# A convolution read out of PSUM, step sizes folded into the mixing matrix, and a norm applied by ScalarE, in a two-layer kernel

### What does this kernel compute?

```python
zxbcdt = u @ W_in.T                      # z 512 | xBC 640 | dt 4
dt = softplus(dt + dt_bias)
xBC = silu(causal_depthwise_conv(xBC, taps=4) + b_conv)
x, Bm, Cm = split(xBC, [512, 64, 64])
x_scaled = x * dt;  A_dt = -exp(A_log) * dt
Y = Y_diag + Y_off                       # state-space scan over chunks
#   Y_diag[l] = sum_{s<=l} (C[l].B[s]) * exp(sum of A_dt over s+1..l) * x_scaled[s]
#   state     = decay * state + sum_s B[s] * exp(sum of A_dt over s+1..end) * x_scaled[s]
g = (Y + x * D) * silu(z)
y = g * rsqrt(mean(g * g) + 1e-5) * norm_w
x = layernorm(x + y @ W_out.T)
```

### What does the change do?

Three banks now carry the projections (`lane_a`, `lane_b`, `lane_c`); the x transposes share a bank with the off-diagonal product. The copy into `raw` goes, and the three taps of the convolution read the projection in PSUM. The three columns that need the previous group's end get their terms from GpSimd (`halo_terms`, five small operations for each group) and one narrow addition. The step size dt enters the mixing matrix and, with the end decay, a weighted B for each head, so that `xsd` and `xdc` go, and the state update becomes four products of 128 columns instead of one of 512. The layer norm is applied by ScalarE with a bias that GpSimd forms. The fifth convolution moves from slot 3 part 0 to slot 2 part 1, and `decay_sums` moves behind the segment sums.

```diff
+        lane_a, lane_b, lane_c = bank[3], bank[1], bank[0]
+        T_LANE = (lane_b, lane_a)
+        XBC_LANE = (lane_b, lane_a, lane_c, lane_b, lane_a)
+        Z_LANE = (lane_c, lane_b, lane_b, lane_c)
+        SEG_LANE = (lane_c, lane_a, lane_b, lane_c)
 # GpSimd
+            def halo_terms(n, b):
+                ...
+                pool.tensor_tensor(hfix[:, b], tail[:, b], weight[0], ALU.mult).then_inc(c_fix, 1)
+                pool.tensor_tensor(hpart[:, 0, :, 0:2], tail[:, b, :, 1:3], weight[1], ALU.mult).then_inc(c_fix, 1)
+                pool.tensor_tensor(hpart[:, 1, :, 0:1], tail[:, b, :, 2:3], weight[2], ALU.mult).then_inc(c_fix, 1)
+                ...
+            def state_weight(n, b):
+                pool.wait_ge(c_e, NT * (n + 1))
+                pool.tensor_tensor(dw[:, b], dtv[:, b], ee[:, :, :, P - 1], ALU.mult).then_inc(c_dw, 1)
             def inv_std_chunk(k, c):
                 ...
+                pool.tensor_tensor(nmr[:, c:c + 1], wide_i[:, 0:1], mv[:, c, 0:1], ALU.subtract).then_inc(c_ln3r, 1)
+                pool.wait_ge(c_ln3r, 4 * k + 3)
+                pool.tensor_tensor(nmr[:, c:c + 1], nmr[:, c:c + 1], rstd[:, c:c + 1], ALU.mult).then_inc(c_ln3r, 1)
             def step(s, b, i, nxt):
                 ...
-                    pool.tensor_tensor(xsd[:, u], xtk[:, u], dtv[:, b, c].unsqueeze(2).broadcast_to([P, HEADS, HEADDIM]),
-                                       ALU.mult).then_inc(c_xsd, 1)
-                    ...
-                    pool.tensor_tensor(xdc[:, u], xsd[:, u], ee[:, c, :, P - 1:P].broadcast_to([P, HEADS, HEADDIM]),
-                                       ALU.mult).then_inc(c_xdc, 1)
+                    if nxt and c == 0:
+                        halo_terms(nxt[0], nxt[1])
 # ScalarE
             def xbc_in(n, b, j, place=None, in_xc=False):
-                copy(raw[:, j, TAPS - 1:], src[:])
+                act.wait_ge(c_fix, FIX * (n + 1))
+                copy(tail[:, b, j], src[:, TOK - TAPS + 1:])
                 act.activation(xc[:, b, j] if in_xc else acc[:, j % 2], src[:], ACT.Identity, bias=cb[:, j:j + 1],
                                scale=cw[:, j, TAPS - 1:TAPS]).then_inc(c_xin, 1)
+            def ln3_apply(k, c):
+                act.wait_ge(c_ln3r, 4 * k + 4)
+                act.activation(y3[:, c], y3[:, c], ACT.Identity, bias=nmr[:, c:c + 1],
+                               scale=rstd[:, c:c + 1]).then_inc(c_x3, 1)
 # VectorE
             def conv(n, b, j, in_xc=False, in_early=False):
+                dve.tensor_tensor(sums[:, 0:TAPS - 1], sums[:, 0:TAPS - 1], hfix[:, b, j], ALU.add).then_inc(c_cv, 1)
                 for tap in range(TAPS - 1):
-                    dve.scalar_tensor_tensor(sums, raw[:, j, tap:tap + TOK], cw[:, j, tap:tap + 1], sums, ALU.mult, ALU.add).then_inc(c_cv, 1)
+                    late = TAPS - 1 - tap
+                    dve.wait_ge(c_cv, TAPS * (XB * n + j) + tap + 1)
+                    dve.scalar_tensor_tensor(sums[:, late:], src[:, 0:TOK - late], cw[:, j, tap:tap + 1], sums[:, late:],
+                                             ALU.mult, ALU.add).then_inc(c_cv, 1)
             def project(slot, nxt, part):
-                    conv(n, b, {(1, 0): 1, (1, 1): 2, (2, 0): 3, (3, 0): 4}[slot, part])
+                    conv(n, b, {(1, 0): 1, (1, 1): 2, (2, 0): 3, (2, 1): 4}[slot, part])
             def step(s, b, i, nxt):
-                    dve.tensor_tensor(gm[:, u], small[:, P:2 * P], upto[:], ALU.mult).then_inc(c_gm, 1)
-                    dve.tensor_copy(btk[:, u], small[:, 0:D_STATE]).then_inc(c_btk, 1)
+                    dve.tensor_tensor(small[:, P:2 * P], small[:, P:2 * P], upto[:], ALU.mult).then_inc(c_gm, 1)
+                    dve.tensor_tensor(bw[:, u], small[:, 0:D_STATE].unsqueeze(1).broadcast_to([P, HEADS, D_STATE]),
+                                      dw[:, b, c].unsqueeze(2).broadcast_to([P, HEADS, D_STATE]), ALU.mult).then_inc(c_bw, 1)
                     ...
-                    dve.tensor_tensor(mm_[:, u], ee[:, c], gm[:, u].unsqueeze(1).broadcast_to([P, HEADS, P]),
-                                      ALU.mult).then_inc(c_m, 1)
+                    for h in range(HEADS):
+                        m = dve.scalar_tensor_tensor(mm_[:, u, h], ee[:, c, h], dtv[:, b, c, h:h + 1], small[:, P:2 * P],
+                                                     ALU.mult, ALU.mult)
+                    m.then_inc(c_m, 1)
                     ...
-                        ln3_apply(k - 2, (c - 2) % NT)
 # TensorE
             def step(s, b, i, nxt):
-                    pe.wait_ge(c_xdc, k + 1)
-                    pe.wait_ge(c_btk, k + 1 + 1)
-                    pe.matmul(ps_ds[0:D_STATE, :], btk[:, u], xdc[:, u].rearrange("p h d -> p (h d)"),
-                              start=True, stop=True).then_inc(c_ds, 1)
+                    pe.wait_ge(c_xtk, k + 1 + 1)
+                    pe.wait_ge(c_bw, k + 1 + 1)
+                    for h in range(HEADS):
+                        mm = pe.matmul(ps_ds[0:D_STATE, h * HEADDIM:(h + 1) * HEADDIM], bw[:, u, h], xtk[:, u, h],
+                                       start=True, stop=True)
+                    mm.then_inc(c_ds, 1)
```

More of the change, by code:

```diff
@@ L36 @@
 DT_STEPS = 11
-DT0, XBC0, Z0, ACS0, SEG0 = 2, 3, 8, 10, 11
+FIX = 5
 RES = 4
@@ L63, in build @@
         ps_gate, ps_up, ps_down, ps_t = bank[0:2], bank[2:4], bank[4:6], bank[6:8]
-        small, ps_x, ps_y, ps_yoff, ps_ds, ps_g = bank[2:8]
-        def ring(i):
-            return bank[i % 2]
+        small, ps_y, ps_yoff, ps_ds, ps_g = bank[2], bank[4], bank[5], bank[6], bank[7]
+        ps_x = ps_yoff
+        lane_a, lane_b, lane_c = bank[3], bank[1], bank[0]
+        T_LANE = (lane_b, lane_a)
+        DT_LANE = lane_c
+        XBC_LANE = (lane_b, lane_a, lane_c, lane_b, lane_a)
+        Z_LANE = (lane_c, lane_b, lane_b, lane_c)
+        SEG_LANE = (lane_c, lane_a, lane_b, lane_c)
+        ACS_LANE = lane_a
         X2_AT, XBC_AT = 6, 9
@@ L97, in build @@
         nw = sb("nw", [P, HEADS], F32)
+        tail = sb("tail", [P, BATCH, XB, TAPS - 1], F32)
+        hfix = sb("hfix", [P, BATCH, XB, TAPS - 1], F32)
+        hpart = sb("hpart", [P, 2, XB, TAPS - 1], F32)
         win_h = sb("win_h", [P, KT, D_IN], F32R)
@@ L114, in build @@
         mvb = sb("mvb", [P, NT, 2], F32)
+        nmr = sb("nmr", [P, NT], F32)
         veb = sb("veb", [P, NT], F32)
@@ L297, in build @@
         c_xin = sem("xbc_copied")
-        c_halo = sem("halo_copied")
+        c_fix = sem("halo_terms")
         c_cv = sem("conv_steps")
@@ L304, in build @@
         c_tr = sem("x_token_major")
-        c_btk = sem("b_tok_ready")
+        c_bw = sem("b_weighted_ready")
         c_G = sem("cb_done")
         c_gm = sem("cb_masked")
+        c_dw = sem("state_weight_ready")
         c_m = sem("mixing_ready")
         c_xtk = sem("x_tok_ready")
-        c_xsd = sem("x_dt_ready")
-        c_xdc = sem("x_decayed_ready")
         c_xd = sem("x_skip_ready")
@@ L334, in build @@
         c_w1r = sem("mlp1_piece_loaded")
-        c_init = sem("ssm_memory_cleared")
+        c_init = sem("conv_tail_cleared")
         d_x = sem("x3_loaded")
@@ L550, in _ @@
             inv_std(GROUPS - 2, mvb, veb, rstdb, s_ln2, s_ln2r)
-            pool.wait_ge(c_xbc, 1)
-            pool.memset(raw[:, :, 0:TAPS - 1], 0.0).then_inc(c_halo, 1)
+            def halo_terms(n, b):
+                if not isinstance(n, int) or n > 1:
+                    pool.wait_ge(c_xin, XB * (n - 1))
+                weight = [cw[:, :, tap:tap + 1].broadcast_to([P, XB, TAPS - 1 - tap]) for tap in range(TAPS - 1)]
+                pool.tensor_tensor(hfix[:, b], tail[:, b], weight[0], ALU.mult).then_inc(c_fix, 1)
+                pool.tensor_tensor(hpart[:, 0, :, 0:2], tail[:, b, :, 1:3], weight[1], ALU.mult).then_inc(c_fix, 1)
+                pool.tensor_tensor(hpart[:, 1, :, 0:1], tail[:, b, :, 2:3], weight[2], ALU.mult).then_inc(c_fix, 1)
+                pool.wait_ge(c_fix, FIX * n + 2)
+                pool.tensor_tensor(hfix[:, b, :, 0:2], hfix[:, b, :, 0:2], hpart[:, 0, :, 0:2], ALU.add).then_inc(c_fix, 1)
+                pool.wait_ge(c_fix, FIX * n + 4)
+                pool.tensor_tensor(hfix[:, b, :, 0:1], hfix[:, b, :, 0:1], hpart[:, 1, :, 0:1], ALU.add).then_inc(c_fix, 1)
+            pool.memset(tail[:], 0.0).then_inc(c_init, 1)
+            pool.wait_ge(c_init, 1)
+            halo_terms(0, 0)
             inv_std(GROUPS - 1, mvb, veb, rstdb, s_ln2, s_ln2r)
-            pool.wait_ge(s_down, GROUPS)
-            pool.memset(tail[:], 0.0).then_inc(c_init, 1)
             def masked_decay(n, t):
@@ L607, in step @@
                         masked_decay(nxt[0], 3)
+                    if nxt and c == 3:
+                        state_weight(nxt[0], nxt[1])
                     if c == 3:
@@ L614, in _ @@
                 masked_decay(0, t)
+            state_weight(0, 0)
             pool.wait_ge(s_x2, NT * GROUPS)
@@ L771, in z_silu @@
```

(84 more changed lines are left out.)

51 lines of the change are left out of this document (18 added, 33 removed).

### What does the profiler show before the change?

The page is one execution under the profiler, slowest core; times in us unless marked ns, Lnnn a source line. Parts: engine busy times, 40 slices in busy tenths (PEclk is TensorE's granted clock), DMA queues, the critical chain, the costliest instruction groups (busy, mean ns, idle before and its releaser), DMA issues. The chain is left out here.

```text
span 1399.5 us, 20257 instructions
## 1 busy us (share of the span) xinstructions
PE 1288.1 (92%) x7032; PEld 1048.9 (75%) x7032; DVE 959.6 (69%) x1630; ACT 613.2 (44%) x1108; POOL 547.5 (39%) x521
## 2 busy tenths in 40 slices
PE   6699999999999999998998988989989799999994
PEld 6577888888888888887665655656656688888884
DVE  3487635444445453436688888788797799999997
ACT  3243323232323232335757657656663444444431
POOL 1254200000000000001476576575676457677765
PEclk9899999999999999999999999998999899999997
DMA  5122001010100000000010010010110100000000
GB/s 181 45 77 94 31 1 30 1 31 0 31 1 30 0 15 30 8 8 11 16 34 24 27 34 15 26 41 7 34 41 8 46 1 30 30 30 30 30 16 30
DMA packets 30392, 41.27 MB, mean 29 GB/s; under 512 B 2433, under 2 KB 22913, under 8 KB 30209
## 3 DMA queue, kind: packets, MB, share of 16 engines
q1 hardware_dynamic: 30336, 40.53, 8.8%
HBM read 27.94 MB, written 12.58 MB: 29 GB/s over the span
## 5 line engine op out<-in xcount | busy, mean ns | idle before, releaser
L1047 DVE TENSOR_TENSOR hb<-gl,bank 128x512 f32<-128x512 f32 x128 | 88.0, 687 | 199.0 <-PE bank L46 196.4
L657 ACT ACTIVATE hh<-hb 128x512 fp32r<-128x512 f32 x128 | 80.9, 632 | 182.5 <-DVE hb L1047 182.5
L696 ACT ACTIVATE gl<-bank 128x512 f32<-128x512 f32 x128 | 76.6, 598 | 179.5 <-PE bank L46 179.4
L1010 DVE TENSOR_TENSOR hl<-hb,hh 128x512 fp32r<-128x512 f32 x128 | 95.9, 749 | 84.5 <-ACT hh L657 84.5
L524 POOL TENSOR_TENSOR veb<-mvb,eps 128x4 f32<-128x4 f32 x8 | 1.8, 230 | 349.9 <-DVE mvb L1027 349.9
L1139 DVE SCALAR_TENSOR_TENSOR acc<-raw,cw,acc 128x512 f32<-128x512 f32 x108 | 110.6, 1024 | 19.1 <-ACT acc L761 16.5
L44 PE MATMUL bank<-xt_l,w_h 128*128 128x512 f32 x256 | 105.0, 410 | 16.1 <-DVE xt_l L1010 14.2
L640 POOL TENSOR_TENSOR dhl<-dab,dhh 128x512 fp32r<-128x512 f32 x64 | 100.4, 1591 | 30.6 <-ACT dhh L657 30.6
L44 PE MATMUL bank<-at_l,w_hi_a 128*128 128x512 f32 x256 | 103.3, 403 | 1.3 <-DVE at_l L1010 1.0
L45 PE MATMUL bank<-xt_h,w_l 128*128 128x512 f32 x256 | 103.6, 405 | 0.0
L46 PE MATMUL bank<-xt_h,w_h 128*128 128x512 f32 x256 | 103.5, 404 | 0.0
(11 more groups left out here) (217 smaller groups left out, 3866.1 us busy)
## 6 DMA issues: line engine op xcount, KB each, us to landing
xg<-x_scratch SPq DMA_DIRECT2D x16, 512.0 KB, 4.0
xall<-in_x SPq DMA_DIRECT2D x8, 512.0 KB, 7.8
xg<-in_xt SPq DMA_DIRECT2D x8, 512.0 KB, 4.8
x_scratch<-rows_out SPq DMA_DIRECT2D x8, 512.0 KB, 3.2
x_scratch<-rows_out SPq DMA_DIRECT2D x16, 256.0 KB, 2.2
out<-rows_out SPq DMA_DIRECT2D x8, 512.0 KB, 3.2
wq<-in_codes SPq DMA_DIRECT2D x12, 256.0 KB, 2.7
sc<-in_scales SPq DMA_DIRECT2D x12, 256.0 KB, 3.0
```

What stands on the lines that cost most here:

```text
L657: return act.activation(dst, src, ACT.Copy)
L696: act.activation(gl[:, n % 2], ps_gate[n % 2][:], ACT.Gelu_apprx_tanh).then_inc(s_gelu, 1)
L1010: return dve.tensor_tensor(dst, src, hi.bitcast(F32), ALU.subtract)
L1047: dve.tensor_tensor(hb[:, n % 2], gl[:, n % 2], ps_up[n % 2][:], ALU.mult).then_inc(s_h, 1)
```

### What were the times without the change?

| | before |
|---|---|
| median of 3 runs | 1397.97 us (1394.99 to 1403.28) |
| the profiled execution: time, span | 1401.69 us, 1399.5 us |
| busy TensorE matmul, VectorE | 1288.1 us (92%), 959.6 us (69%) |
| busy ScalarE, GpSimd | 613.2 us (44%), 547.5 us (39%) |
| mean granted TensorE clock | 0.959 of full speed |
| 800 to 856 us (state-space stage): matmul, VectorE, ScalarE, GpSimd busy | 49.38, 46.47, 35.66, 35.27 us |
| the same stretch: granted clock | 0.94 |

### What was expected?

The prediction took VectorE to set TensorE's gaps, with TensorE the next limit. About 6.5 us of VectorE time saved per group became about 5 us in each of seven groups, 35 us in all, giving 1363 us, range 1342 to 1386 us.

### Did it help?

The edit saved 1.8% of the run time.

The changed kernel takes 1375.57 us (median of 4 runs, 1372.24 to 1377.32) against 1396.85 us of the kernel before in the same comparison. The ratio is 0.9824 with a 95% interval of 0.9803 to 0.9845: 1.8% faster, some 21 us. The forecast was 1363 us.

What follows compares the result with a forecast made beforehand.

Steps and rivals of the forecast that it cites:

- TensorE's gaps are set by VectorE though TensorE is the fuller engine: State-space stage: VectorE works without a break through slots 1 to 3; TensorE stands still 2.55 us and 1.62 us.
- The forecast had the state update wait for them no more: State update: GpSimd loses two wide products and gains small ones, and the update no longer waits for them; no size given.
- A saving of 6.5 us of VectorE time in a group: VectorE, each group: 4.5 us from convolution and 3.2 us from the norm, less 1.2 us for mixing and weighted B.
- the 0.68 us that a simpler operation of the same size had suggested: VectorE's convolution: a tap costs 1.02 us from SBUF, a same-size product with one operand in PSUM 0.68 us.
- The other two terms: VectorE: the norm's move to ScalarE saves 3.2 us a group; mixing matrix and weighted B cost 0.3 us more a slot.
- The split state update costs TensorE nothing: TensorE's state update: hardly any cost, as eight narrow diagonal-product matmuls take 1.16 us against 1.04 us for two wide ones.
- 5 us less in a group: Seven groups with projections: most of two gaps (4.2 us) and half of the clock's loss go, 35 us in all.
- two gaps of TensorE: State-space stage: 2.55 us ahead of the state update and 1.62 us for late convolution and copy of C; most should go.
- the clock's loss of 3 us: TensorE behind the second gap: state update takes 1.97 instead of 1.04 us; about 3 us a group lost, half should go.
- Held banks as the way to a slower kernel: Banks held through three taps, plus ScalarE's end-of-slot waits: at 1.5 us a slot, 1408 us; slower had chance 0.06.
- ScalarE's wait for the four serial GpSimd operations: End of each slot: ScalarE waits for GpSimd; together with held banks, 1.5 us a slot would give 1408 us.

### Why was the prediction near, and where it was too high?

The main cause of the result is VectorE time, and most of it comes from taps of the convolution that read PSUM and so are no longer slowed by GpSimd. The change takes 6.4 us of VectorE's work out of a group of about 53 us in the state-space stage, and TensorE's idle time falls from 5.3 to 2.5 us in a group. A group takes 50.4 instead of 53.5 us, and the kernel 1375.57 instead of 1396.85 us, ratio 0.9824 (0.9803 to 0.9845).

- **TensorE's gaps are set by VectorE though TensorE is the fuller engine: right.** The time follows VectorE's busy time in every cut. From the kernel before to the changed one VectorE was busy for 47.5 us less and the kernel took 21 us less. With the convolution put back on a copy in SBUF VectorE had 25.8 us more and the kernel some 13 us more; with the layer norm put back on VectorE 19.4 us more and some 8 us more (1382.72 us, ratio 0.9882). So about half of VectorE's time showed. With one tap of the convolution left out of the changed kernel VectorE had 20.6 us less and the kernel took 1353.16 us, some 20 us less: there all of it showed, and the clock recovered too (0.93 to 0.96 in the late groups). One detail of the forecast's reading was off: the state update waited for the copy of B (`btk`), which follows the masked product, and not for that product.
- **Where the gain comes from.** With the convolution alone put back on a copy in SBUF the kernel took 1387.72 us, ratio 0.9918: reading the taps out of PSUM gives 0.94%, about 13 us. The norm's move gives 0.6%, about 8 us. With dt and decay taken out of the mixing matrix and the weighted B again it took 1376.74 us, ratio 0.9847, no measurable difference. The three differences add up to 1.75% of the 1.76% gained. That they meet so closely is partly luck, as each is uncertain by 4 to 6 us and the last reaches over zero. For the two wide GpSimd products that the folding saves (69.6 us of GpSimd time in the kernel that has them back) no gain can be measured. The forecast had the state update wait for them no more; in the kernel before it had waited 0.9 us for GpSimd in six groups and 14.0 us for VectorE. The new places of the fifth convolution and of the decay sums were not tried by themselves.
- **A saving of 6.5 us of VectorE time in a group: right in sum (6.4 us measured), not in each term.** A tap out of PSUM takes 0.75 us, not the 0.68 us that a simpler operation of the same size had suggested. A tap from SBUF takes 0.75 us too while GpSimd is idle. Three taps with the 0.16 us for the halo save 0.66 us in a block, not 0.9 us. The rest came from elsewhere: the product with the gate, which reads two SBUF operands and was not touched, fell from 1.07 to 0.78 us on average, 1.2 us in a group. The forecast did not have that term, so its sum met the measured one by luck. The other two terms held: the norm took 3.2 us of a group on VectorE before, and the mixing matrix and the weighted B cost 0.3 us more in a slot.
- **The split state update costs TensorE nothing: right.** In the changed kernel the eight narrow matmuls take 1.09 us, against 1.04 us of the two wide ones. The kernel that puts the wide ones back is no faster.
- **5 us less in a group: too high; it was 3.1 us. The step that failed is the last one, where closed gaps are turned into time.** The forecast let most of two gaps of TensorE go (4.2 us, ahead of the state update and of the product of B and C) and half of the clock's loss of 3 us, without a new wait. The two waits did go (3.8 us in a group, with all their releasers). But the first z projection now waits 1.4 us in a group for the taps that hold its bank, and the second place of the clock's loss moved behind that new gap. The mean granted clock stayed 0.94. TensorE stood at 1.2 GHz for 37.5 us of the six groups before and for 37.5 us after, and its busy time fell by 0.3 us in a group, not by 1.5 us.
- **Held banks as the way to a slower kernel: the right danger, the size depends on the taps.** With slow taps from SBUF and the banks held until they are done the kernel took 1402.85 us, ratio 1.0027 (1.0012 to 1.0043). Free early, the same taps gave 1387.72 us. So holding cost 15 us there. The forecast put this case at 1408 us, for 1.5 us in each slot; 1.5 us in each of 28 slots on top of its 1363 us makes 1405 us. What holding costs with the fast taps was not tried by itself; the wait in the trace is 8.5 us in six groups, and the clock's fall comes on top. ScalarE's wait for the four serial GpSimd operations, the other half of that danger, does not show: the 30 norms on ScalarE in 640 to 1060 us have 0.0 us of idle time before them, and only the last two, after 1060 us, wait 4.5 us for GpSimd.

The clock's part is best seen at one place of the changed kernel. This is TensorE in slot 2 of a late group:

```profile
948.18 1.12 PE L1655 MATMUL bank<-state,ct 64*128 64x512 f32 x2
950.87 0.50 PE L44 MATMUL bank<-win_l,xt_h 128*128 128x512 f32 x1 [1.57 <-DVE acc L1153]
...
952.80 1.97 PE L1666 MATMUL bank<-xtk,bw 128*64 128x128 f32 x8
```

And VectorE at the same time:

```profile
948.28 0.19 DVE L1149 TENSOR_TENSOR acc<-acc,hfix 128x3 f32<-128x3 f32 x1
948.50 2.32 DVE L1153 SCALAR_TENSOR_TENSOR acc<-bank,cw,acc 128x509 f32<-128x509 f32 x3
950.73 0.29 DVE L1226 TENSOR_TENSOR bank<-bank,upto 128x128 f32<-128x128 f32 x1
```

VectorE comes 1.6 us late with the taps. The eight matmuls of the state update 2 us further on take 1.97 us, where they take 1.09 us at the full clock. TensorE was at 1.2 instead of 2.4 GHz. In the first of these two stretches of 3 us it was busy for 1.43 us only; the granted clock is the third number from the end:

```profile
948.18:951.18 3.00, 1.43 (x4) 0.59 (x4) 2.89 (x7) 2.80 (x8) 2.01 (x4) 1.00 0.26 87
951.18:954.18 3.00, 3.00 (x13) 2.19 (x12) 2.93 (x9) 1.74 (x4) 2.84 (x7) 0.63 0.00 0
```

So a late VectorE is paid for twice, once in the gap and once in the clock behind it. Of the six gaps of more than 1.5 us at this place in 672 to 1040 us, five were followed by such a fall within 1.5 us, and the first was not. With one tap left out the two parts were 1.6 and 1.9 us in a group. The Trainium skill (TensorE: Matmul & The Clock Gate, "Part 1: The HAM clock gate") says that "the default state is throttled, and activity releases the throttle"; the rows agree as far as the gap goes, with 0.63 behind it. They do not agree where the clock fell to 0.72 behind a block of narrow products, for which the profile shows 3.00 of 3 us busy.

The Trainium skill (VectorE: DVE Perf Modes, "Rules for kernel authors") advises for elementwise work on a matmul's output to accept the plain rate from PSUM, or to copy it to SBUF first if many operations follow. Here three operations follow, and the copy lost: 0.93 us a tap on average from the copy against 0.75 us out of PSUM, and about 13 us of the kernel's time.

### What carries over to other kernels?

Count an engine as the limit by whose late results the fullest engine waits for, not by its busy share: here VectorE, busy for 83% of the stage in the kernel before, set the pace of TensorE at 90%, and giving GpSimd its two wide products back cost nothing that could be measured. Price an operation at what it costs beside its neighbours: the same norm took 0.81 us on VectorE in one kernel and 0.41 us in the other. When an intermediate copy is dropped and its readers move to PSUM, the bank is held longer, so price the two together; it paid here because the readers also became faster, by getting clear of GpSimd, while slow readers on held banks made the kernel no faster than before (ratio 1.0027). When closed gaps are added up, look for the wait that comes last next, and count the clock's recovery only if no gap is left in its place.

### What did the runs show of the hardware?

- How long a VectorE operation on two wide SBUF operands takes hangs on what GpSimd does meanwhile. These are two convolutions of three taps from SBUF in the kernel before, and GpSimd's work beside the first; beside the second GpSimd did nothing:

```profile
801.66 4.43 DVE L1139 SCALAR_TENSOR_TENSOR acc<-raw,cw,acc 128x512 f32<-128x512 f32 x3
...
843.69 2.33 DVE L1139 SCALAR_TENSOR_TENSOR acc<-raw,cw,acc 128x512 f32<-128x512 f32 x3 [1.91 <-ACT acc L761]
```

```profile
801.56 1.08 POOL L590 TENSOR_TENSOR xdc<-xsd,ee 128x512 f32<-128x512 f32 x1
802.61 2.93 POOL L564 TENSOR_TENSOR au<-upto,adt 128x512 f32<-128x512 f32 x2
```

Alone, the taps from SBUF are as fast as those from PSUM (2.33 and 2.32 us for three); beside GpSimd they take 4.43 us. In the kernel before, the 38 single taps with no GpSimd work beside them took 0.75 us each, and the longest of the others 1.67 us. All 108 taps out of PSUM in the changed kernel took 0.75 us, whatever GpSimd did. So reading from PSUM is not faster here, it is undisturbed. The untouched product with the gate took 0.69 us where GpSimd was idle and up to 2.33 us elsewhere. The norm, which reads one wide tensor from SBUF, was slowed as well: 0.41 us in the two cases with GpSimd idle, 0.81 us on average. The Trainium skill (GPSIMD Engine Reference, "Specifications") has the two engines share their SBUF interfaces, with contention where a VectorE instruction has two SBUF inputs or runs in a 2-port perf mode. The taps and the product with the gate agree with the first; which case the norm falls under no run here shows.
- A block of 24 matmuls of four columns, 2.9 us without a gap and 3.00 of 3 us busy in the profile, was followed by a fall of the clock in six of seven groups of the changed kernel (0.72 in the next 3 us of one of them) and in four of seven of the kernel before. With six wide matmuls set between the narrow ones it was not in any of seven. The kernel took 1379.4 us (ratio 0.9868) against 0.9824 all the same, and a later fall in the same group was longer.
